# Weight pieces of the next layers issued behind other events of the unit

### What does this kernel compute?

```python
def attn_layer(x, Wqkv, qs, ksc, Wo):           # x (256, 128), 16 heads of 64, window 32
    q, k, v = split(x @ Wqkv)                   # Wqkv (128, 3072)
    q, k = rotary(l2norm(q) * qs), rotary(l2norm(k) * ksc)
    return local_attention(q, k, v) @ Wo        # each window looks at itself and the one before

def ffn_layer(x, g, bln, W1, b1, W2, b2):
    a, gate = split(layernorm(x) * g + bln) @ W1 + b1   # W1 (128, 682)
    return a * gelu(gate) @ W2 + b2

for layer in range(6):
    x = x + attn_layer(shift_tokens(x), ...)
    x = x + ffn_layer(shift_tokens(x), ...)
```

### Which lines change?

SyncE issues the same pieces with the same bytes, behind other semaphores and in another order. In the steady layers: raw piece 0 goes out once the attention products of the unit before are done (pv_mm[1]), raw pieces 1 and 2 behind the output projection of that unit (f_mm at F_OUT), the Wv pieces behind the transposes k = 0 and k = 3 of the unit; in the odd unit Wo's first piece goes out behind pv_mm[1], its second with raw piece 3 behind the output projection, both W1 pieces behind transpose k = 0 and W2 behind transpose k = 3. For layer 1, Wv goes out behind the fourth projection of unit 0 (body 0), Wo behind its transpose k = 0 and W1 and W2 behind its transpose k = 3; the raw pieces of layer 2 go out behind the output projection of unit 0 and the transpose k = 0 of unit 1. The copies even_values no longer wait for the scores. Nothing else is touched.

```diff
                 load_w2(sync, wts, loaded, w_2, layer)
 
         sync.wait_ge(zeroed, ZEROED)
-        for layer in range(DEPTH):
+
+        sync.wait_ge(proj_mm[3], 1)
+        v_piece(1, 0)
+        v_piece(1, 1)
+        sync.wait_ge(qk_tr[0], 1)
+        o_piece(1, 0)
+        o_piece(1, 1)
+        even_values(0)
+        sync.wait_ge(qk_tr[3], 1)
+        w1_piece(1, 0)
+        w1_piece(1, 1)
+        w2_piece(1)
+        sync.wait_ge(f_mm, F_OUT)
+        raw_piece(2, 0)
+        raw_piece(2, 1)
+        sync.wait_ge(qk_tr[0], 2)
+        raw_piece(2, 2)
+        raw_piece(2, 3)
+        even_values(1)
+        for layer in range(1, DEPTH):
             n = 2 * layer
-            if layer:
-                sync.wait_ge(proj_mm[1], n + 1)
-                raw_piece(layer + 2, 0)
-                sync.wait_ge(proj_mm[3], n + 1)
-                raw_piece(layer + 2, 1)
+            sync.wait_ge(pv_mm[1], n)
+            raw_piece(layer + 2, 0)
+            sync.wait_ge(f_mm, N_F * (n - 1) + F_OUT)
+            raw_piece(layer + 2, 1)
+            raw_piece(layer + 2, 2)
             sync.wait_ge(qk_tr[0], n + 1)
             v_piece(layer + 1, 0)
-            sync.wait_ge(sc_mm[0], n + 1)
             even_values(n)
+            sync.wait_ge(qk_tr[3], n + 1)
             v_piece(layer + 1, 1)
-            sync.wait_ge(sc_mm[1], n + 1)
+            n = 2 * layer + 1
+            sync.wait_ge(pv_mm[1], n)
             o_piece(layer + 1, 0)
-            n = 2 * layer + 1
-            sync.wait_ge(proj_mm[1], n + 1)
+            sync.wait_ge(f_mm, N_F * (n - 1) + F_OUT)
             o_piece(layer + 1, 1)
-            if layer == 0:
-                raw_piece(2, 0)
-                raw_piece(2, 1)
-            sync.wait_ge(proj_mm[3], n + 1)
-            raw_piece(layer + 2, 2)
+            raw_piece(layer + 2, 3)
             sync.wait_ge(qk_tr[0], n + 1)
-            raw_piece(layer + 2, 3)
-            sync.wait_ge(sc_mm[0], n + 1)
+            w1_piece(layer + 1, 0)
+            w1_piece(layer + 1, 1)
             even_values(n)
-            w1_piece(layer + 1, 0)
-            sync.wait_ge(sc_mm[1], n + 1)
-            w1_piece(layer + 1, 1)
+            sync.wait_ge(qk_tr[3], n + 1)
             w2_piece(layer + 1)
         for t in range(TILES):
             sync.wait_ge(y_out, t + 1)
```

### Where does the old version spend its time?

One profiled execution on the slowest core, in us unless ns is written; L12 is line 12 of the kernel. 1 busy time (PEld: TensorE's weight loads), 2 busy tenths in 40 slices (PEclk: granted clock), 3 DMA queues, 4 the chain that ended last, 5 costly groups with the idle time before them and its releaser, 6 DMA issues.

```text
span 272.0 us, 10591 instructions; the slowest of 8 cores (268.8 to 272.0 us)
## 1 busy us (share of the span) xinstructions
PE 249.8 (92%) x4337; PEld 179.1 (66%) x4337; DVE 191.8 (71%) x386; ACT 194.8 (72%) x404; POOL 149.1 (55%) x171
## 2 busy tenths in 40 slices
PE   8998799989989988988989999899899899999784
PEld 3864245766767675666667668676776676777563
DVE  2798755948949777757769589588596795894423
ACT  3693547597696795795796895977967849759354
POOL 6500695673765754853845937758559267165000
PEclk9999999999999999999999999999999999999899
DMA  6997017446135164153164161430420601102000
GB/s 132 189 263 199 2 40 167 128 100 141 41 100 157 33 138 116 39 127 90 41 142 100 50 166 44 109 96 24 121 78 2 161 3 22 43 2 61 22 12 10
DMA packets 13999, 23.87 MB, mean 88 GB/s; under 512 B 2176, under 2 KB 6144, under 8 KB 13952
## 3 DMA queue, kind: packets, MB, share of 16 engines
q1 hardware_dynamic: 13808, 23.13, 34.7%
q10 hardware_dynamic: 144, 0.07, 0.1%
HBM read 17.47 MB, written 0.13 MB: 65 GB/s over the span
## 4 chain that ended last, share of the span: by engine, by line
PE 63%; ACT 12%; issue 7%; SPq 6%; DMA 4%; DVE 3%; POOL 3%; DVEq 0%; ACTq 0%; POOLq 0%
PE psum L963 15%; PE psum L1045 8%; PE psum L1023 8%; PE psum L952 6%; PE psum L928 4%; DMA wraw<-in_w_qk 4%; PE psum L996 4%; ACT L187 4%; PE psum L930 3%; PE psum L929 3%; PE psum L1070 3%; SPq L162 2%; PE psum L1099 2%; PE psum L1054 2%; ACT gl L1265 2%
## 5 line engine op out<-in xcount | busy, mean ns | idle before, releaser
L838 POOL TENSOR_TENSOR qk<-qk 128x512 f32<-128x512 f32 x48 | 61.4, 1281 | 34.3 <-DVE qk L1342 34.3
L1342 DVE TENSOR_TENSOR qk<-psum,tab 128x1024 f32<-128x1024 f32 x48 | 58.4, 1219 | 4.7 <-ACT sqr L1173 4.4
L861 POOL TENSOR_TENSOR qk<-qk,rn 128x512 f32<-128x512 f32 x48 | 49.1, 1044 | 9.0 <-ACT rn L1188 6.9
L831 POOL TENSOR_TENSOR wl<-wraw,wh 128x512 fp32r<-128x512 f32 x20 | 25.6, 1282 | 41.1 <-ACT wh L1158 41.1
L187 ACT ACT_TABLE_LOAD x29 | 37.2, 1283 | 1.7 <-PEq L1567 1.2
L1234 ACT COPY oT<-psum 128x512 f32<-128x512 f32 x24 | 14.1, 588 | 25.2 <-PE psum L963 24.6
L1349 DVE TENSOR_REDUCE ss<-sqr 128x8 f32<-128x512 f32 x48 | 31.4, 675 | 0.0
L1173 ACT ACTIVATE sqr<-psum 128x512 f32<-128x512 f32 x48 | 28.4, 593 | 3.8 <-PE psum L930 2.3
L1356 DVE TENSOR_REDUCE mx<-psum 128x8 f32<-128x512 f32 x24 | 16.6, 692 | 15.1 <-PE psum L996 14.8
L963 PE MATMUL psum<-first,qk 128*128 128x128 f32 x192 | 26.2, 276 | 0.6 <-POOL qk L861 0.6
L952 PE MATMUL psum<-wv,xs 128*64 128x512 f32 x96 | 26.0, 617 | 0.1
(11 more groups left out here) (167 smaller groups left out, 496.3 us busy)
## 6 DMA issues: line engine op xcount, KB each, us to landing
wraw<-in_w_qk SPq DMA_DIRECT2D x24, 256.0 KB, 4.3
v_even<-v_odd SPq DMA_DIRECT2D x36, 130.0 KB, 2.4
wv<-in_w_v SPq DMA_DIRECT2D x12, 256.0 KB, 3.3
wo<-in_w_o SPq DMA_DIRECT2D x12, 256.0 KB, 3.7
w<-in_w SPq DMA_DIRECT2D x12, 170.5 KB, 3.1
w<-in_w SPq DMA_DIRECT2D x6, 192.0 KB, 3.7
v_even<-v_odd SPq DMA_DIRECT2D x12, 65.0 KB, 2.0
pr<-in_rope SPq DMA_DIRECT2D x1, 256.0 KB, 6.6
```

The costliest lines, as they stand in the source:

```text
L838: nc.gpsimd.tensor_tensor(c, c, s[:, :, ::-1, :], ALU.add).then_inc(rope_added[k], 1)
L861: nc.gpsimd.tensor_tensor(h, h, w, ALU.mult).then_inc(qk_done[k], 1)
L1342: nc.vector.tensor_tensor(qk[:, k, :, :].rearrange("p w (h d) -> p w h d", d=DH), src, table, ALU.mult).then_inc(roped[k], 1)
```

### How fast was the old version?

| | before |
|---|---|
| time, median of 3 runs | 273.63 us (273.55 to 275.72) |
| the profiled execution's own time | 273.78 us |
| its span, slowest of 8 cores | 272.0 us (core 6) |
| spans of the cores | 268.8 to 272.0 us |
| granted clock of TensorE by core | 0.994 to 1.000 |
| PE busy | 249.8 us (92%) |
| DVE, ACT, POOL busy | 71%, 72%, 55% |
| chain that ended last | PE 63%, ACT 12%, issue 7%, SPq 6%, DMA 4% |
| raw piece, 256 KB, issue to landing | 4.3 us, median of 24 |
| copy into v_even, 130 KB, issue to landing | 2.4 us, median of 36 |
| Wv, Wo, W1, W2 pieces, issue to landing | 3.3, 3.7, 3.1, 3.7 us |
| instruction queues | q8 35 packets, 0.57 MB; q14 12 packets, 0.10 MB |

### Faster or slower?

Run time went down by 1.2%.

The changed kernel takes 270.64 us (median of 4 runs, 270.53 to 270.9) against 273.63 us: ratio 0.9877, 95% interval [0.9837, 0.9916]. Times are those of the slowest core.

The account below looks back on a forecast made before the run. The prediction took TensorE, busy for 92% of the span, to bound the kernel. From 273.6 us it took off 3.3 us of stalls and added 0.2 us of new ones: 270.5 us, range 268.5 to 273.6.

Parts of the forecast that it names:

- 18.57 us is what a unit needs, and the longer ones hold a stall: Steady units between output projections: same work, so the stalls in those of 20.03 and 19.98 us go in full, 2.87 us.
- in a steady unit the chain of waits is almost all TensorE: Units between output projections: offered with TensorE's 92% busy share as the ground that TensorE bounds the kernel.
- the sum: Whole kernel: 273.6 us less 3.3 us of stalls removed plus 0.2 us of new stalls gives 270.5 us.
- The unit of 19.47 us: An early unit holding 0.90 us of stall; half was to go, since the early pieces get bunched there.
- New stalls in the scores, 0.2 us: Score products, short instructions with three pieces running shortly before them: new stalls were to give back 0.2 us.
- The slowest core sets the time, and the cores that stall least gain less: Across cores: the slowest determines the kernel's time, and cores with least stall gain less; no separate size given.
- The strongest way to the other side: Pieces bunched behind the output projection slow v_even copies and score fetches: 0.7 us in five layers, 277.1 us; slower by over 1% 0.06.

### Why was the prediction right in the time, and the step of it that missed?

A unit here is one tile of one layer; the n-th ends at the n-th output projection. The main cause of the measured 2.99 us (273.63 to 270.64 us, ratio 0.9877) is what the prediction named. Weight pieces in flight delayed the 16 KB packets that bring TensorE its instructions, and TensorE ran out of them in the middle of attention products; the change takes the pieces away from there. Before, the instruction packet of the fourth unit took up to 2.4 us and TensorE stood for 0.78 to 2.15 us, 1.33 us in the mean of the eight cores; in the changed kernel it stands for 0.50 to 0.78 us, 0.61 us in the mean. Of the 2.0 us by which the mean core got shorter, 1.6 us lie in the second, fourth and fifth unit. Cutting 127 of 128 bytes of the weights of layers 2 to 5 out of the kernel before, with its order kept, brought the fourth unit from 20.04 to 19.38 us and its stall to 0.68 us in the mean; cutting them out of the changed kernel brought nothing more (ratio 0.9876, against 0.9877 with them). The units show this more firmly than the totals: the kernel before without these bytes had a ratio of 0.9933 [0.9907, 0.9960], about half of the change's gain, where the delay alone called for 0.988. Part of the gap is the second unit, whose weights kept their bytes; the rest is open.

Point by point:

- "18.57 us is what a unit needs, and the longer ones hold a stall": the longer units do hold a stall, but the stall is only partly the weights' doing. This is the step that failed: it let the stalls of the fourth and fifth unit go in full. These units were to fall to 18.57 us, 2.87 us together; on core 6 they went from 20.03 and 19.98 to 19.22 and 19.14 us, 1.65 us together. The other 1.22 us stay with no weight packet in flight, as the eleventh unit had shown before the change: it took 19.24 us in the mean of the cores, and no piece goes out after 216 us. With 84 more instructions ahead of all, the fourth, fifth and eleventh unit fell to 18.6 us and the seventh rose to 19.34 us. So where in the instruction stream a unit lies mostly decides whether it stalls, and the traffic lengthens the stall. It is not the count of instructions alone: with all units 2.4 us later and TensorE's instructions unchanged, three of eight cores passed the fourth unit in 18.6 us or less.
- "... in a steady unit the chain of waits is almost all TensorE": in the unit of 18.57 us it is 12.7 us of TensorE, 3.7 us of ScalarE, 0.7 us of VectorE and 1.5 us of issue. TensorE was busy for 17.85 of the 18.57 us, and the sum does not use the chain's shares, so nothing hangs on it.
- The unit of 19.47 us was to give half of its 0.90 us, 0.45 us. It gave 0.74 us on core 6, all but 0.16 us; the mean of the cores fell from 19.27 to 18.75 us. With the new order during layer 0 alone it did so too.
- New stalls in the scores, 0.2 us: none came that can be told. The third and the sixth to tenth unit take what they took before in the mean of the cores, but for 0.06 us more in the sixth and 0.11 us less in the seventh.
- The sum came out at 270.5 us, by other terms, and that it lies within 0.2 us of the measured time is in part luck. Core 6 gained 4.1 us: 1.65 in the fourth and fifth unit, 0.74 in the second, 1.13 ahead of the first output projection, 0.79 in the last unit; the eleventh gave 0.53 back. The 1.13 us are a difference between executions: core 6 alone was late there before (50.40 us against 49.2 to 49.4 on the others), since a raw piece that is issued at the start of the kernel, ahead of all that the change moves, landed at 27.93 us, and in the changed kernel at 26.81 us. The 0.79 us go with the clock: in the last unit of core 6 before it was at 0.53 and 0.61 in two stretches of 2 us, and at 1.00 after.
- "The slowest core sets the time, and the cores that stall least gain less": core 0 gained 0.5 us, core 1 3.5 us. The mean of the eight cores fell by 2.0 us, the slowest by 3.1 us, and this third of the gain was in no term of the sum. It comes from the spread between cores, and in part from falls of the clock. In 18 executions of the kernel before on one chip, the mean clock was below 0.9955 in 41 of 144 core records (one core in one execution), and the slowest core was among these in 15 of the 18; on another chip it was 57 of 136. With the new order in layers 1 to 5 alone it was 3 of 32 on the first chip, and in the changed kernel 2 of 32, whose chip is not known. That the falls become fewer is measured, but not that the weights alone make them: in the changed kernel with 84 more instructions ahead they were 34 of 80, with its weight pieces where they are. That a fall follows a long stall was seen on a core that stood for 2.42 us and then ran at 0.50 for 3.4 us; another core that stood for 2.15 us kept 1.00. Why a core falls in the last unit was tried and not settled: with all units 2.4 us later only one of eight profiled cores fell there, but the clock had fallen in the first unit already in seven of them, so that run does not decide.
- The strongest way to the other side, 277.1 us from bunched pieces that delay the copies and the fetches of the scores: it did not come. The copies land in 2.4 us as before and the raw pieces in 4.1 us in the place of 4.3.

By parts: the new order in layers 1 to 5 alone gives a ratio of 0.9899 [0.9845, 0.9954], that during layer 0 alone 0.9971 [0.9936, 1.0005].

The clock's part has a rule beside it: the Trainium skill, TensorE: Matmul & The Clock Gate, Part 1, says that "the default state is throttled, and activity releases the throttle". The trace agrees: the granted clock was 1.00 while TensorE was busy for 0.58 of 3 us, and 0.50 in the 3.4 us after.

### What carries over to other kernels?

When TensorE stops amid many short matmuls with "issue" as the only releaser, look at the packet of the instruction queue just before and at what else the DMA engines carry then; bulk loads that have slack are then worth moving behind the output projection or another stretch of longer matmuls, as here. Check also whether a stall is there with no traffic: that part answers mostly to the number of instructions ahead, so any edit that adds or removes some on TensorE can move a stall of 0.5 us and more to another unit, for better or worse. And in a kernel timed by its slowest of eight cores, price a stall on the worst core, not on the mean.

### What was not expected of the hardware?

- In the fourth unit a 16 KB instruction packet took 0.90 to 1.30 us with no other packet of its core in flight (all eight cores of the changed kernel) and up to 2.4 us among weight packets (core 1 before), and TensorE's next product came 1.2 to 1.5 us after its end in all 16 cases looked at.
- With no other packet in flight the stall was still 0.50 to 0.78 us (fourth unit of the changed kernel; 0.50 us on core 6).
- Four filler matmuls of 128 columns in the place of each one of 512 in the first unit were not neutral: ratio 0.9957 in the place of 0.9877 against before, as the stalls changed their places and the mean clock was below 0.9955 in 34 of 80 core records.
- Two extra VectorE operations of 1.22 us in unit 0 made the kernel about 4.5 us longer than the changed one (1.0039 less 0.9877, of 275.58 us), of which 2.4 us are the operations themselves; TensorE stood for 3.10 to 4.84 us, and on seven of eight profiled cores its clock was then 0.50 for 3.4 or 6.8 us.
